# Memsets ahead of GpSimd's gathers, and the input's addition on GpSimd, in the node update of a graph block

### Which function is being tuned?

```python
xn = _layernorm(x, axis=-1)
x = x + gnn(xn, edge_index, ...) + mix(xn[None], ...)[0]
x = x + ffn(_layernorm(x, axis=-1)[None], ...)[0]

# gnn, after the edges' softmax:
agg = segment_sum(alpha[:, :, None] * xl[src], dst, num_segments=N)
out = agg.reshape(N, OUT_DIM) + bias
h = elu(out) + xn
mu = mean(h, axis=-1); var = mean(square(h - mu), axis=-1)
return (h - mu) * rsqrt(var + LN_EPS) * gamma + beta

# ffn, the choice of the expert and the place in it:
logits = x @ gate_w + gate_b
idx = argmax(softmax(logits)); pos = cumsum(one_hot)[idx] - 1; kept = pos < C
```

### What does the change do?

The three memsets are issued ahead of the gathers, and only 12 of the 20 gathers (three groups of four tiles) are issued at the start; those of the fourth and fifth group follow after the roots of the first and second group. VectorE no longer adds the normed input (and the -1 of the ELU) to the attention's result; GpSimd adds the normed input in a `tensor_tensor` of its own, and the -1 is left out, as the layer norm that follows takes out any constant of a row. The join of ELU parts is split from the statistics: VectorE does the join of a group, then the residual of the group before, then the statistics. GpSimd's second root of a group now stands ahead of the first root of the next one.

```diff
-            for n in range(TILES):
-                pool.indirect_dma_start(acc[:, n, :, :].rearrange("p h c -> p (h c)"), None, m.d_hist,
-                                        bass.IndirectOffsetOnAxis(ap=m.final[:, n:n + 1], axis=0)).then_inc(fetched[n // 4], 16)
             pool.memset(neghalf[:, :], -0.5).then_inc(s["init"], 1)
             pool.memset(before[:, 0:1, :], 0.0).then_inc(s["init"], 1)
             pool.memset(pack[:, :, DIM + 2:HEAD_COLS], 0.0).then_inc(s["packed"], 1)
+            def fetch(b):
+                for n in range(4 * b, 4 * b + 4):
+                    pool.indirect_dma_start(acc[:, n, :, :].rearrange("p h c -> p (h c)"), None, m.d_hist,
+                                            bass.IndirectOffsetOnAxis(ap=m.final[:, n:n + 1], axis=0)).then_inc(fetched[b], 16)
+            for b in range(3):
+                fetch(b)
             pool.wait_ge(s["init"], 2)
...
+
+            def add_input(b):
+                pool.wait_ge(s["hid"], b + 1)
+                pool.tensor_tensor(hid[:, b % 2, :, :], hid[:, b % 2, :, :], m.xn[:, 4 * b:4 * b + 4, 0:DIM], ALU.add).then_inc(s["joined"], 1)
             for b in range(FOURS):
-                roots(b, "var1", ve1, rs1, "rstd1")
+                add_input(b)
                 if 1 <= b:
                     roots(b - 1, "var2", ve2, rs2, "rstd2")
+                roots(b, "var1", ve1, rs1, "rstd1")
+                if b + 3 < FOURS:
+                    fetch(b + 3)
             dispatch(0)
...
                 if b >= 2:
-                    act.wait_ge(s["hid"], 2 * b - 3)
+                    act.wait_ge(s["hid"], b - 1)
...
                 dve.scalar_tensor_tensor(out=hid[:, q, :, :], in0=out[:, q, :, :], scalar=0.0, in1=low[:, q, :, :], op0=ALU.max, op1=ALU.add).then_inc(s["hid"], 1)
-                dve.wait_ge(s["hid"], 2 * b + 1)
-                dve.scalar_tensor_tensor(out=hid[:, q, :, :], in0=hid[:, q, :, :], scalar=-1.0, in1=m.xn[:, tiles, 0:DIM], op0=ALU.add, op1=ALU.add).then_inc(s["hid"], 1)
-                dve.wait_ge(s["hid"], 2 * b + 2)
+
+            def first_stats(b):
+
+                q, tiles = b % 2, slice(4 * b, 4 * b + 4)
+                dve.wait_ge(s["joined"], b + 1)
                 for i in range(4):
                     dve.bn_stats(st[:, i, :], hid[:, q, i, :]).then_inc(s["stats1"], 1)
...
                 if b < FOURS:
                     mean_rows(b)
+                if 1 <= b < FOURS + 1:
+                    hidden(b - 1)
                 if 2 <= b < FOURS + 2:
                     residual(b - 2)
                 if 1 <= b < FOURS + 1:
-                    hidden(b - 1)
+                    first_stats(b - 1)
```

More of the change, by code:

```diff
@@ L1510, in node_update @@
     sb = lambda name, shape, dt=F32: ctx.enter_context(nc.sbuf_tensor(name, shape, dt))
-    s = sem_set(nc, m.sems, "upd", "init row den share out neg_part low_e mixps hid stats1 aggr1 var1 rstd1 turned x1 stats2 aggr2 var2 rstd2 shift norm normps normt logits gex gexed oh posps gate_chain packed placed kept scattered")
+    s = sem_set(nc, m.sems, "upd", "init row den share out neg_part low_e mixps hid joined stats1 aggr1 var1 rstd1 turned x1 stats2 aggr2 var2 rstd2 shift norm normps normt logits gex gexed oh posps gate_chain packed placed kept scattered")
     fetched = [m.sems.enter_context(nc.semaphore(f"upd_fetched{b}")) for b in range(TILES // 4)]
@@ L1711, in hidden @@
             def hidden(b):
-                q, tiles = b % 2, slice(4 * b, 4 * b + 4)
+                q = b % 2
                 dve.wait_ge(s["low_e"], b + 1)
                 dve.scalar_tensor_tensor(out=hid[:, q, :, :], in0=out[:, q, :, :], scalar=0.0, in1=low[:, q, :, :], op0=ALU.max, op1=ALU.add).then_inc(s["hid"], 1)
-                dve.wait_ge(s["hid"], 2 * b + 1)
-                dve.scalar_tensor_tensor(out=hid[:, q, :, :], in0=hid[:, q, :, :], scalar=-1.0, in1=m.xn[:, tiles, 0:DIM], op0=ALU.add, op1=ALU.add).then_inc(s["hid"], 1)
-                dve.wait_ge(s["hid"], 2 * b + 2)
+            def first_stats(b):
+                q, tiles = b % 2, slice(4 * b, 4 * b + 4)
+                dve.wait_ge(s["joined"], b + 1)
                 for i in range(4):
```

### Where does the old version spend its time?

One profiled execution on the slowest core, in us unless ns is written; L12 is line 12 of the kernel. 1 busy time (PEld: TensorE's weight loads), 2 busy tenths in 40 slices (PEclk: granted clock), 3 DMA queues, 4 the chain that ended last, 5 costly groups with the idle time before them and its releaser, 6 DMA issues. The chain is left out here.

```text
span 1378.8 us, 24446 instructions
## 1 busy us (share of the span) xinstructions
PE 1138.9 (83%) x5685; PEld 838.5 (61%) x5685; DVE 1076.6 (78%) x2310; ACT 835.5 (61%) x3252; POOL 807.0 (59%) x844
## 2 busy tenths in 40 slices
PE   7969789888889989888888989898773553999994
PEld 4537577666667767666666666677552442565652
DVE  5957889998999999899999999999952883044445
ACT  2421278887878888788888887788851231222220
POOL 5217777777777777777777777777805125013133
PEclk9979999999999999999999999999987665899997
DMA  6576578878788888788888877778414313345420
GB/s 167 200 243 187 167 190 208 209 201 198 200 198 207 208 205 202 195 198 206 207 205 208 204 205 189 204 205 210 122 47 135 95 54 138 112 112 150 124 83 16
DMA packets 162621, 234.91 MB, mean 170 GB/s; under 512 B 40085, under 2 KB 131490, under 8 KB 161747
## 3 DMA queue, kind: packets, MB, share of 16 engines
q1 hardware_dynamic: 118434, 127.66, 33.3%
q0 software_dynamic: 41216, 103.67, 29.8%
q10 hardware_dynamic: 2880, 2.66, 0.6%
HBM read 187.01 MB, written 48.91 MB: 171 GB/s over the span
## 5 line engine op out<-in xcount | busy, mean ns | idle before, releaser
L1456 ACT ACTIVATE e_prod<-gathered_rows,e_prod 128x64 f32<-128x64 f32 x2728 | 670.4, 334 | 5.7
L1010 POOL DMA_INDIRECT gathered_rows<-d_xl,e_idx x576 | 549.4, 954 | 175.5 <-issue 163.3
L1400 PE MATMUL bank<-e_prod,e_selt 128*128 128x260 f32 x1408 | 363.7, 404 | 41.7 <-DVE e_acc L1127 21.3
L1400 PEld LDWEIGHTS bank<-e_prod,e_selt 128*128 128x128 f32 x1408 | 273.2, 199 | 96.1 <-issue 46.9
L1346 PE MATMUL bank<-e_xr,e_sel 128*128 128x256 bf16 x2112 | 294.6, 277 | 1.8 <-DVE e_sel L1080 0.4
L1351 PE MATMUL bank<-gathered_rows,ident 128*128 128x256 f32 x704 | 220.6, 395 | 46.5 <-DMA gathered_rows<-d_xl,e_idx 32.5
L1346 PEld LDWEIGHTS bank<-e_xr,e_sel 128*128 128x128 bf16 x2112 | 206.5, 99 | 73.2 <-issue 9.0
L1105 DVE TENSOR_REDUCE e_score<-e_edge 128x16 f32<-128x1024 f32 x176 | 213.0, 1210 | 0.3
L1010 POOL DMA_INDIRECT gathered_rows<-d_xl,src_cols x128 | 122.7, 958 | 71.3 <-issue 36.1
L1351 PEld LDWEIGHTS bank<-gathered_rows,ident 128*128 128x128 f32 x704 | 108.0, 194 | 69.1 <-DMA gathered_rows<-d_xl,e_idx 49.0
L1881 POOL DMA_INDIRECT out_dram<-f_out,f_index x32 | 44.9, 1404 | 160.8 <-DVE f_out L1996 155.9
(11 more groups left out here) (314 smaller groups left out, 1101.1 us busy)
## 6 DMA issues: line engine op xcount, KB each, us to landing
e_xr<-d_xr SPq DMA_DIRECT2D x176, 192.0 KB
d_hist<-e_acc SPq DMA_DIRECT2D x176, 130.0 KB
e_drow<-d_rel SPq DMA_DIRECT2D x176, 128.0 KB
w_rows<-in_L_ffn_w_dram SPq DMA_DIRECT2D x16, 1024.0 KB, 7.2
gathered_rows<-d_xl,e_idx POOLq DMA_INDIRECT x576
d_in<-zero SPq DMA_DIRECT2D x6, 1032.0 KB, 5.0
e_rows<-d_rows SPq DMA_DIRECT2D x22, 192.5 KB
d_xr<-a_xr SPq DMA_DIRECT2D x20, 192.0 KB, 2.0
```

What stands on the lines that cost most here:

```text
L1010: pool.indirect_dma_start(xl[:, q.slot * G + g, :], None, m.d_xl, bass.IndirectOffsetOnAxis(ap=column, axis=0)).then_inc(gathered[q.slot], 16)
L1400: last = pe.matmul(ps_agg[b], selt[:, b, g, :], flat(prod[:, b, g, :, :]), start=(g == 0), stop=(g == G - 1))
L1456: last = act.activation(prod[:, b, g, h, 0:HEAD], xl[:, q.slot * G + g, h * HEAD:h * HEAD + HEAD], ACT.Copy, scale=prod[:, b, g, h, HEAD:H ...
```

### How long did it take before?

| what | value |
|---|---|
| median of 3 runs | 1382.27 us (1379.01 to 1382.58) |
| the profiled execution's own time | 1380.51 us |
| its span in the profile | 1378.8 us |
| VectorE busy over the span | 1076.6 us (78%) |
| GpSimd busy over the span | 807.0 us (59%) |
| TensorE busy over the span | 1138.9 us (83%) |
| 1040 to 1060 us: VectorE, GpSimd busy | 0.00 us, 15.15 us |
| 1060 to 1080 us: VectorE, GpSimd busy | 19.30 us, 1.22 us |
| 1120 to 1140 us: VectorE, GpSimd busy | 18.56 us, 6.29 us |
| first read of the experts' rows issued | at 1167.60 us |

### Did it help?

Faster: a run takes 1.5% less time than it did.

The changed kernel takes 1360.06 us (median of 4 runs, 1355.02 to 1362.24) against 1380.64 us before (the three runs above and one more of 1378.71 us): 20.6 us less, a ratio of 0.985 with a 95% interval of 0.981 to 0.988. A second measurement, on another occasion beside its own runs of the kernel before, gave 1355.19 us against 1382.64 us, a ratio of 0.980 (0.976 to 0.984). The profiled execution took 1358.6 us, with a span of 1356.7 us.

A forecast was written before the change was run, and what follows sets the result against it. The node update was taken to stand wholly on the path, paced by VectorE, which first waits 28.16 us for GpSimd's memsets. 13.9 + 4.9 + 4.2 - 2.5 = 20.5 us less gave 1362 us, range 1356.5 to 1368.5.

The forecast's parts named there:

- The start: Node update: with the memsets ahead, VectorE needs only the first four gathers and starts 17.2 us earlier.
- Given back at once: First group: about 2.0 us waiting for the second four gathers, 1.3 us for the exposed GpSimd addition; lead 13.9 us.
- The addition hidden in the other four groups: GpSimd's addition hides behind the residual's 5 us; 1.23 us of VectorE work goes each time, 4.9 us.
- The two root waits: VectorE's two waits of 2.1 us end, as the second root now precedes the first statistics: 4.2 us.
- TensorE's positions: VectorE's 4.46 us wait for them grows by some 2.5 us, since TensorE's chain of turns and mixes hardly shortens.
- The tail and the rest: Last dispatches move with VectorE's last residual; expert weights load some 15 us later but are not needed before 1173 us.

### Why was the prediction right, and which of its terms were not?

The main cause of the measured 20.6 us is the wait that the prediction named: VectorE stood 28.16 us for three GpSimd memsets that were queued behind all twenty gathers. With only those memsets moved ahead the kernel took 1368.69 us against 1382.04 us, and the node update was 12.2 us shorter, of 22.7 us for the whole change. The other 10.5 us are mainly waits for GpSimd's roots that went (3.17 us for the first root behind the last gather, 4.19 us for roots behind each other) and 2.0 us less waiting for TensorE; GpSimd's additions came to nothing over the five groups. That the forecast of 20.5 us met 20.6 us was luck beyond the main term. Two of its terms were wrong by some 4 us in opposite directions, the stage itself got 22.7 us shorter in the profile, and a second measurement of the same two kernels gave 27.5 us (1355.19 against 1382.64 us), with a time below the stated range of 1356.5 to 1368.5 us.

- **The start.** Forecast 17.2 us earlier; VectorE's first work on gathered rows began 10.3 us after its last instruction of the attention in place of 28.7 us, 18.5 us earlier. Right but for 1.3 us, most of it counted twice: the 2.8 us to the landing run from the gather's start (1039.07 to 1041.93 us for the fourth), so they hold its 0.95 us on GpSimd, which the forecast had counted already. With the memsets put back behind the first twelve gathers the kernel took 1362.87 us against 1355.19 us beside it, and VectorE's first wait was 18.47 us.
- **Given back at once.** Forecast 2.0 us for the second four gathers and 1.3 us for the first group's bare addition; the lead fell from 18.5 to 14.7 us, with a wait of 2.60 us for the landing and one of 2.36 us for the addition in place of 1.25 us of VectorE's own work. Right within half a microsecond for the two together.
- **The addition hidden in the other four groups, 4.9 us.** This step failed. It held in the second and third group, 1.25 us each. In the fourth and fifth, GpSimd's addition ran beside VectorE's first pass over the residual of the group before, and that pass took 3.60 and 3.58 us (in both profiles of the changed kernel) in place of 1.67 us: 1.93 us lost for 1.25 us saved. With GpSimd's addition held back until that pass was over, the pass took 1.67 us again and the node update was 3.7 to 4.7 us shorter, of which 1.9 us surely belong to the edit and the rest in part to the clock that TensorE was granted. With the addition given back to VectorE the kernel took 1358.6 us and the node update was 0.8 to 1.8 us shorter than with it on GpSimd. So the offload as placed, forecast at 4.9 us less 1.3 us, was worth nothing or slightly less than nothing.
- **The two root waits, 4.2 us.** They went, 2.10 and 2.09 us. The step was right for this path but too small as a price of the order: with the roots in their old order in the changed kernel, waits of 2.14 and 2.15 us came back, the addition then also met the first pass of the third group (4.30 us), and the node update was 7.4 to 8.4 us longer.
- **TensorE's positions, 2.5 us given back.** This step failed in its sign. The prediction took TensorE's chain as fixed. VectorE's wait fell from 4.46 us to 1.73 us (0.46 us in a second profile of the changed kernel), at least 2.7 us gained instead; less a new wait of 0.67 us for the gate's first logits. From the second group's first transposes to the first positions TensorE needed 14.3 us before (1105.58 to 1119.84) and 10.8 us after (1086.07 to 1096.88): it no longer idled 2.20 us ahead of these transposes but ran on from the mixes (the products with the linear attention's weights), and it was granted a clock of 0.84 over this stretch in place of 0.64, with 1.00 (2.4 GHz) from the transposes to 1089.40 us. The kernel with only the memsets moved had 0.64 and a wait of 4.39 us, like the one before; so the higher clock goes with the closer groups in these runs, but nothing else tested that link. Here are TensorE's rows of before, then of after:

```profile
1105.58 0.93 PE L1796 MATMUL bank<-ident,u_pack 128*128 128x128 f32 x4 [2.20 <-ACT u_pack L1621]
1107.40 0.99 PE L1787 MATMUL bank<-gate_w,u_normt 128*128 128x8 f32 x4 [0.89 <-ACT u_normt L1626]
```

```profile
1086.07 0.60 PE L1810 MATMUL bank<-ident,u_pack 128*128 128x128 f32 x4
1087.01 0.58 PE L1801 MATMUL bank<-gate_w,u_normt 128*128 128x8 f32 x4 [0.34 <-ACT u_normt L1636]
```

- **The tail and the rest.** The dispatches moved with VectorE's last residual, as forecast (34.9 us from the fourth shift to the end before, 34.7 us after), and the later load of the expert weights (first issue at 1075 in place of 1062 us) cost nothing.

Term by term it reads, in us: 18.5 (start) - 2.6 (second landing) - 1.1 (first group's addition) + 2.5 (second and third group's) - 1.4 (fourth and fifth group's) + 4.2 (root waits) - 0.7 (first logits) + 2.7 (positions) = 22.1, of 22.7 measured in the profile; the remaining 0.6 us are small gaps between instructions that were not traced to a cause.

Why two instructions on different engines exclude each other here can be read from which pairs did. VectorE's first pass reads two tensors in SBUF and was held; its second pass reads one in SBUF and one in PSUM, and the statistics read one, and neither was slowed by the same addition (1.65 us and 1.40 us beside it). The Trainium skill, in "SBUF — State Buffer", section "Who interferes with whom", says that a VectorE instruction with two SBUF inputs contends with a GpSimd instruction that reads SBUF. In its section "SBUF: two separate sides" it says that whichever of the two starts first has the port pair that they share for the whole instruction. By that rule one of VectorE's four instructions should last as long as the addition. The trace agrees: one is 2.41 us beside a 2.36 us addition, the median 0.48 us. It agrees the other way round too: with the addition back on VectorE, a GpSimd root that started just after it took 1.91 to 1.95 us in place of 1.01 to 1.05 us.

What stays open: the whole-time medians of the changed kernel differ by 4.9 us between its two measurements, of which its two profiles show only 1.0 us in the node update. The medians with the addition back on VectorE (1358.6 us) and with it held back (1355.97 us) lie between or beside them, so the small differences above rest on one or two profiles' stage lengths and not on the medians.

### What carries over to other kernels?

Look first at what is queued ahead of the instruction a stalled engine waits for: a 0.1 us memset behind 25 us of gathers costs like the gathers, and so does a root of one microsecond behind another. Before giving elementwise work to GpSimd, ask what VectorE runs at that very moment: here, beside an instruction with two SBUF tensors, the work was not hidden but cost more than it saved, and beside one that reads PSUM or a single tensor it was hidden. Such a block shows as a longer busy row, with no idle time and no releaser, so compare the least, median and greatest length of one instruction.

### What did the runs show of the hardware?

- A GpSimd `tensor_tensor` of 128x1024 f32 took 2.17 to 2.36 us against 1.22 us for the same addition on VectorE. Beside it, a VectorE `scalar_tensor_tensor` of 128x256 with both tensors in SBUF was stretched from 0.48 us to 2.41 us, and to 3.06 us in the kernel with the roots in their old order. The other way round, a GpSimd `tensor_tensor` of 128x4 went from 1.01 to 1.05 us to as much as 1.95 us beside VectorE's addition.
- Some gathers took longer on GpSimd when VectorE was busy: among the first twelve, one was 1.65 us and one 1.52 us in the changed kernel, while all twelve were 0.94 to 0.96 us where VectorE stood idle (memsets behind them). Both started during VectorE's multiplication of the mean rows, which also reads two SBUF tensors. Against a simple rule, the gathers of the fourth group that started with VectorE's join and with its first pass (1058.70 and 1059.95 us), two SBUF tensors each as well, took 0.95 us. This was seen, not tested.
- The granted TensorE clock in the same stretch of the same program was 0.76 in one profile and 0.82 in another, and the stretch took 19.3 and 18.0 us.
